# More input tiles transposed by DMA, and later x tiles loaded through GpSimd's queue

### What does this kernel compute?

```python
# x: (8, 2048, 1024) float32
def attn(x, W):                       # W: (2048, 1024)
    kv = x @ W.T
    K, V = kv[..., :1024], kv[..., 1024:]
    scores = einsum('bqd,bkd->bqk', x, K) + causal_mask
    return x + einsum('bqk,bkd->bqd', softmax(scores), V)

def ffn(x, rail_maker, rail_up_proj, w_cproj):
    xr = x.reshape(b, t, 64, 16)
    y = einsum('btri,hrij->bthrj', xr, rail_maker)
    z = einsum('bthrj,hrkj->bthrk', y, rail_up_proj)
    return gelu(z.reshape(b, t, -1)) @ w_cproj.T      # 16384 -> 1024

x = x + attn(layernorm(x), W)
x = x + ffn(layernorm(x), ...)
```

### What does the change do?

From tile 4 on, instead of tile 10, the transposed tile comes from the DMA transpose; TensorE's transposes and VectorE's copies of tiles 4 to 9 fall away (both are under `q < NP`). The loads of x tiles 5 to 15 move from the sync queue, where the first of them waited until value-weight chunk 6 had arrived, to GpSimd's queue, between the value weights and the key weights, without that wait.

```diff
-    NP = 10
+    NP = 4
...
     def sync_program(e):
-        for q in range(NT):
-            if q == 5:
-                e.wait_ge(d_wv[6], 16)
+        for q in range(5):
             e.dma_start(out=x_t[:, q, :], in_=x_h[q * 128:(q + 1) * 128, :]).then_inc(d_x[q], 16)
         for q in range(NP, NT):
             e.wait_ge(a_xl, q + 1)
...
         for c in range(NCH):
             e.dma_start(out=wv_bf[:, c, :], in_=wvT_h[c * 128:(c + 1) * 128, :]).then_inc(d_wv[c], 16)
+        for q in range(5, NT):
+            e.dma_start(out=x_t[:, q, :], in_=x_h[q * 128:(q + 1) * 128, :]).then_inc(d_x[q], 16)
         for c in range(NCH):
             e.dma_start(out=wk_bf[:, c, :], in_=wkT_h[c * 128:(c + 1) * 128, :]).then_inc(d_wk, 16)
```

### Where does the old version spend its time?

The page is one execution under the profiler, slowest core; times in us unless marked ns, Lnnn a source line. Parts: engine busy times, 40 slices in busy tenths (PEclk is TensorE's granted clock), DMA queues, the critical chain, the costliest instruction groups (busy, mean ns, idle before and its releaser), DMA issues.

```text
span 1106.7 us, 17328 instructions; the slowest of 8 cores (1103.8 to 1106.7 us)
## 1 busy us (share of the span) xinstructions
PE 1066.6 (96%) x5207; PEld 466.2 (42%) x5312; DVE 791.0 (71%) x1216; ACT 468.1 (42%) x604; POOL 436.6 (39%) x459
## 2 busy tenths in 40 slices
PE   4899999998999999999999999999999999999997
PEld 2444444443444444444444444444444444444443
DVE  3760345446887878778887777887878878887786
ACT  4443332224544444444444444444444444444442
POOL 5220011036343443526162626343443526162654
PEclk9999999999999999999999999999999999999999
DMA  9934024385522415050505041322414050405024
GB/s 193 263 58 76 12 41 69 65 113 89 82 37 41 58 20 77 1 78 1 76 1 77 2 75 19 59 39 39 59 19 75 3 77 1 77 1 77 1 114 190
DMA packets 66871, 67.98 MB, mean 61 GB/s; under 512 B 44000, under 2 KB 44000, under 8 KB 66528
## 3 DMA queue, kind: packets, MB, share of 16 engines
q0 software_dynamic: 21024, 39.86, 24.2%
q1 hardware_dynamic: 45760, 27.01, 9.8%
HBM read 88.08 MB, written 8.39 MB: 87 GB/s over the span
## 4 chain that ended last, share of the span: by engine, by line
PE 93%; DMA 2%; DVE 2%; issue 2%; ACT 0%; POOL 0%; DVEq 0%; ACTq 0%; SPq 0%; POOLq 0%
PE PS L475 70%; PE PS L418 5%; PE PS L403 5%; PE PS L443 5%; PE PS L392 4%; PE PS L467 4%; DMA wv_bf<-wvT 2%; DMA x_t<-x 1%; DVE x_t L632 0%; DVE x_t L707 0%; POOL wv_bf L207 0%; PE PS L378 0%; DVE negmax L698 0%; PE PS L433 0%; DVE U L632 0%
## 5 line engine op out<-in xcount | busy, mean ns | idle before, releaser
L632 DVE TENSOR_TENSOR x_t<-PS,x_t 128x512 f32<-128x512 f32 x640 | 439.4, 688 | 165.2 <-PE PS L475 163.2
L815 ACT ACTIVATE h<-PS 128x2048 bf16<-128x2048 f32 x128 | 240.3, 1877 | 192.4 <-PE PS L467 192.4
L475 PE MATMUL PS<-T,h 128*128 128x512 bf16 x1017 | 261.9, 380 | 1.1 <-issue 1.0
L284 POOL TENSOR_TENSOR T<-wlo 128x512 bf16<-128x512 bf16 x64 | 71.8, 1147 | 301.7 <-DVE S L670 301.7
L284 POOL TENSOR_TENSOR T<-whi,T 128x512 bf16<-128x512 bf16 x120 | 139.0, 1190 | 57.5 <-DVE S L670 55.4
L780 ACT COPY x_t<-PS 128x512 f32<-128x512 f32 x128 | 74.6, 583 | 186.8 <-PE PS L475 186.8
L475 PEld LDWEIGHTS PS<-T,h 128*128 128x128 bf16 x1024 | 95.0, 98 | 120.6 <-issue 15.3
L475 PE MATMUL PS<-T,S 128*128 128x512 bf16 x501 | 129.8, 379 | 2.2 <-DVE x_t L632 1.6
L475 PE MATMUL PS<-whi,h 128*128 128x512 bf16 x495 | 130.3, 380 | 1.4 <-DVE U L632 0.6
L475 PE MATMUL PS<-whi,S 128*128 128x512 bf16 x500 | 129.6, 379 | 1.1 <-issue 0.3
L475 PE MATMUL PS<-wlo,S 128*128 128x512 bf16 x501 | 129.8, 379 | 0.6
(11 more groups left out here) (81 smaller groups left out, 924.5 us busy)
## 6 DMA issues: line engine op xcount, KB each, us to landing
wlo<-wcT POOLq DMA_DIRECT2D x64, 256.0 KB, 7.8
whi<-wcT POOLq DMA_DIRECT2D x64, 256.0 KB, 11.9
x_t<-x SPq DMA_DIRECT2D x16, 512.0 KB, 15.6
y<-x_t SPq DMA_DIRECT2D x16, 512.0 KB, 3.5
wv_bf<-wvT POOLq DMA_DIRECT2D x8, 256.0 KB, 16.7
wk_bf<-wkT POOLq DMA_DIRECT2D x8, 256.0 KB, 28.2
abA<-abp POOLq DMA_DIRECT2D x1, 1024.0 KB, 10.2
abB<-abp POOLq DMA_DIRECT2D x1, 1024.0 KB, 16.2
```

Source lines behind the costliest of these rows:

```text
L284: i = e.tensor_tensor(out=out[:, z, :], in0=a[:, z, :], in1=b[:, z, :], op=ALU.subtract)
L475: i = e.matmul(bank(bk), A[:, z, j * 128:(j + 1) * 128], B[:, z, :], start=(first and z == 0), stop=(z == 3), skip_group_check=True)
L632: e.tensor_tensor(out=acc, in0=bank(bk), in1=acc, op=ALU.add).then_inc(v_cpe, 1)
L815: e.activation(out=h[Bk % 2][:, R % 2, :, :, :].rearrange("p z s t -> p z (s t)"), in_=bank(bk, 4).rearrange("p (z k) -> p z k", k=512), f ...
```

### How long did it take before?

| | us |
|---|---|
| median of 3 runs | 1109.53 (1107.55 to 1134.22) |
| profiled execution, its time | 1108.2 |
| its span (slowest core; all cores 1103.8 to 1106.7) | 1106.7 |
| TensorE busy | 1066.6 (96%) |
| VectorE busy | 791.0 (71%) |
| ScalarE busy | 468.1 (42%) |
| GpSimd busy | 436.6 (39%) |
| share of TensorE in the chain that ended last | 93% |

### What was predicted before the run?

TensorE was taken to bound the value stage: tile 5 starts at 45.5, eleven tiles at 3.47 us end at 83.7, 1.3 us of clock makes 85.0 against 82.65. About 2 us slower: 1111 us, 1103 to 1120 (8 in 10).

### Faster or slower?

Slower: a run takes 1.4% more time than it did.

The changed kernel took 1124.28 us (median of 4 runs, 1122.73 to 1124.53), the kernel before 1108.54 us beside it: a ratio of 1.0144, 95% interval 1.0124 to 1.0164. The ratios in this document are of fast executions alone; one of the four of the kernel before, at 1134.22 us, was slow. The profiled execution took 1122.73 us, with a span of 1121.2 us, against 1106.7 before.

The account below looks back on a forecast made before the run.

Parts of the forecast that it names:

- The landing time: Value stage: tile 5's DMA transpose, among x and key-weight loads, was estimated to land in 10 us.
- Tile 4 can follow tile 3 without a pause: Value stage: TensorE was to run tile 4's values straight after tile 3's, until about 38.4 us.
- The pause that was in the sum: Value stage: TensorE, done with tile 4 at about 38.4 us, was to start tile 5 at 45.5.
- The clock after a pause: Value stage: TensorE's clock after the pause ahead of tile 5 was to cost another 1.3 us.
- The slack of the later tiles: Value stage, tiles after 5: more slack was claimed, as their statistics run ahead of TensorE; no size given.
- The other way up: Value stage: transposes might hold up one another and the loads, for some 10 us more; no chance of its own.
- The earlier load gives little: Value stage: tile 5's statistics were to start at about 31.4 us, 1.4 us earlier, behind a VectorE copy.
- The key weights landed by 58 us: Value stage: the key weights were to land behind x but still before 77 us.
- nothing behind the stage gave the loss back: Behind the value stage: the cost of about 2 us was to stay, as TensorE works through to the end.

### Why was the prediction wrong?

The direction was right and the size was not: 1111 us was forecast, with 1120 as the upper bound, and 1124.28 us was measured, 15.7 us above the 1108.54 us of the kernel before and not 2.

**The main cause.** A DMA transpose of one tile is 1056 small packets, and on the shared DMA engines it takes turns with the loads, one packet for one packet. Between 32 and 40 us the profile counts 691 load packets and 691 transpose packets, between 44 and 54 us 871 and 872. At that pace a transpose needs 12 us, and tile 4's first packets came about 3 us after its issue. Tile 4's landed after 18.3 us and tile 5's, partly queued behind it, after 20.3 us, against 3.1 us once the loads were done. TensorE waited 8.32 and 7.21 us for them. By experiment: with the moved loads alone the kernel took 1107.31 us, with the transposes alone 1128.19 us. With the other loads held until tile 4's transpose had landed, that transpose took 3.2 us; with the key weights held, tile 5's took 7.8 us. With the loads issued in half rows, the key-weight packets shrank from 1.8 to 1.1 KB, and a transpose beside them needed 8.6 us instead of 12.1, again with packet counts one for one (1219 to 1229).

The Trainium skill (DMA: Bandwidth & Descriptors, section "Queues, rings and completion order") says that each DMA engine goes round between the queues that have work and changes over only after a whole packet. The counts above agree with it to within one packet. By that rule a queue of 256-byte packets beside one of 3.6 KB packets gets a small share of the bytes, which is what happened to the transposes: 0.18 MB against 2.51.

**The landing time, the term that was mis-sized.** I took 10 us for a transpose among the loads, between the 3.1 us of quiet queues and the 13.4 us of the slowest one that the kernel before has with weight loads beside it. It took 18.3 and 20.3 us. Even the 13.4 us was too low: only 576 load packets moved while that transpose was under way, fewer than its own 1056, and here there were loads until after 56 us. The trace of the kernel before already had the turns. Beside that slow transpose, from 232 to 234 us, its queues moved:

```profile
q0 software_dynamic: 158, 0.29, 80.7%
q1 hardware_dynamic: 161, 0.04, 15.2%
```

A transpose's 1056 packets are 66 on each of the 16 DMA engines, and a load packet took about 0.17 us (93.4% of 16 engines for 8 us, by 691 packets): 11 to 12 us where every one waits for a load packet.

**"Tile 4 can follow tile 3 without a pause" was wrong.** Its transpose was issued at 25.4 us, and I treated the 10 us up to its use as free. It landed at 43.7 us. This pause of 8.32 us was not in the sum at all, and it was the longer of the two. The delay also passed on to tile 5, whose transpose stood behind tile 4's in the same queue. The pause that was in the sum, 7.1 us ahead of tile 5 (38.4 to 45.5 us), was measured as 7.21 us, and that is luck: its transpose landed 10.7 us later than forecast, and tile 4 ended 10.8 us later.

**The clock after a pause, mis-sized.** I took 1.3 us for it. Tiles 4 to 15 took 45.68 us of matmuls (5.29 and 40.39) where twelve times 3.47 is 41.64: 4.0 us. There were two pauses instead of one, and the granted clock was 0.50 (1.2 GHz) from 57 to 60 us.

**The slack of the later tiles held by luck.** From tile 6 on no transposed tile was waited for, as forecast, but only because TensorE had already stood still for 15.5 us. Tile 6's transposed tile landed at 59.0 us, and on the forecast's schedule TensorE would have asked for it at about 49. With the loads in half rows TensorE waited only 2.20 us for tile 5, and then 3.01 us for tile 6.

**The other way up.** The forecast named one: the transposes hold up one another and the loads, for some 10 us more. The first half happened, as tile 5's stood behind tile 4's. The second hardly did: the loads kept about 97% of their packets (725 against 745 in 8 us, the mean of eight cores). It was the loads that held up the transposes.

**What was right.** The earlier load gives little: tile 5's statistics began at 31.77 us instead of 32.83, 1.1 us earlier (1.4 forecast), behind the same VectorE copy. With tiles 0 to 9 left to TensorE this gain can't be told from nothing (ratio 0.9990, 0.9979 to 1.0001). The key weights landed by 58 us, long before their use. And nothing behind the stage gave the loss back.

The sum, as the traces have it: 15.5 us of waits and 4.0 us of lowered clock come in. Out go six transposes on TensorE (0.45 us each between value matmuls, 2.7 us), the wait for tile 5 that the kernel before had (1.97 us) and the clock that it lost there (4.94 less 3.47, 1.5 us). That makes 13.4 us, where the stage ends 14.2 us later (96.83 instead of 82.65) and the span grew by 14.5 us. Of the rest, 0.4 us is tile 3's later start (31.99 instead of 31.57) and 0.4 us is not accounted for. The sum sets core 1 against core 0, the slowest of each kernel. Core 0 was a bad case of the kernel before: on the other seven cores the wait for tile 5 was 0.46 to 1.59 us, and tile 4's values took 3.6 us and not 4.94. So most cores had less to win from the change than the forecast, read from core 0, allowed.

**What stays open.** Between the issue of tile 4's transpose at 25.4 us and its first packets behind 28.5 us nothing of it moves. With the loads behind tile 5 held back, the packets came at once and the whole transpose took 3.2 us. So the gap belongs to the loads that are queued, and not to the moment; how they hold back the first packet no run here shows. Nor was a number of tiles between 4 and 10 tried.

### What carries over to other kernels?

A DMA transpose that is cheap in a quiet stage can be the longest wait in a loading stage. Count its packets in the trace, divide them over the DMA engines, and take at least one load packet's time for each. Keep a transpose on TensorE where its result is needed while large loads run, and hand it to the DMA once they are done. In the kernel before the first one was issued at 57.1 us, when the loads had ended; whether an earlier border would pay was not measured. Holding loads back moves the wait to a later tile: with all loads behind tile 5 held until tile 4's transpose had landed the kernel took 1127.58 us, with the key weights alone held until tile 7's had landed 1120.79, and with nothing held 1124.28.

### What did the runs show of the hardware that was not expected?

- The turns are one for one (691 to 691, 871 to 872) and very unequal in effect. The loads lost about 3% of their packet rate (725 instead of 745 in 8 us, the mean of eight cores), while a transpose's time to landing went from 3.1 us to 18.3 us.
- Splitting a load of whole 4 KB rows into two of half a row did not halve its packets (3.3 KB on average instead of 3.6), while splitting the load that casts to bf16 took them from 1.8 to 1.1 KB of written data.
- With transposes backed up, the sync engine's issue of one took up to 13.0 us in the changed kernel instead of 1.2, so that even issuing is no longer free.
- The pause of 7.21 us in the value stage was followed by at least 3 us at a granted clock of 0.50. Pauses of up to 1.59 us ahead of tile 4, on seven cores of the kernel before, cost nothing behind them: its values took 3.6 us. The pause of 1.97 us on the eighth core was followed by 4.94.
